# Attention and block-quantised FFN on one core: probability products one cycle behind the scores, later inversion of the denominators, other order of loads

## The diff under test

- TensorE issues the scores of cycle j + 1 ahead of the transposes of cycle j, and the products of cycle j follow after other work; transposes and products of the last cycle of a pair go into the next step, behind its first scores.
- ScalarE copies the even groups of transposed probabilities and VectorE the odd ones (they exchange).
- ScalarE inverts the denominators of pair i - 1 after its copy of the first output half in the third cycle of step i; VectorE multiplies by them at the end of the step. The output projection of pair i - 1, its residual and its statistics move to the start of step i + 1, except for the last pairs.
- Transposes of x and of the context are made two pairs ahead, at the end of a step; the prologue makes those of pairs 0 and 1.
- SyncE spills K of the next pair and loads a context ahead of the eight output moves; in the prologue both spills go out before the gathers. x beyond the first four sequences is loaded in three parts on that queue (2, 2 and 8 sequences) and no longer by one load from ScalarE's queue; `fc_rows` is loaded in step 0.

`slot(h)` equals `h` with the constants of this kernel.

```diff
@@ -288,21 +293,28 @@
                                      oT[lo:lo + HD, :, :, :, :].rearrange("p j b k r -> p (j b k r)"))\
                           .then_inc(sm["o_moved"], 16)
+            def load_x(first, n):
+
+                sp.dma_start(X[:, first:first + n, :], x_v[:, first:first + n, :]).then_inc(sm["x_in"], 16)
+
             spill(0, 0)
+            spill(0, 1)
             gather(0, 0, 0)
-            spill(0, 1)
+            spill_v(0)
             gather(0, 0, 1)
-            spill_v(0)
             gather_v(0, 0)
-            sp.dma_start(fc_rows[:, :, :], w_fc.rearrange("(a p) e -> p a e", p=P)).then_inc(sm["fc_in"], 16)
+            load_x(4, 2)
 
             def step(i, par):
+                if ahead(i):
+                    spill(i + 1, 0)
+                if ahead2(i):
+                    load_ctx(i + 2, par)
+                if type(i) is int and i == 0:
+                    sp.dma_start(fc_rows[:, :, :], w_fc.rearrange("(a p) e -> p a e", p=P)).then_inc(sm["fc_in"], 16)
                 if from_step(i, 1):
                     move_out(i - 1)
                 if ahead(i):
-                    spill(i + 1, 0)
-                    if type(i) is not int or i < NPAIR - 2:
-                        load_ctx(i + 2, par)
                     gather(i + 1, 1 - par, 0)
                     spill(i + 1, 1)
                     gather(i + 1, 1 - par, 1)
@@ -314,6 +326,10 @@
                 if ahead(i):
                     spill_v(i + 1)
                     gather_v(i + 1, 1 - par)
+                if type(i) is int and i == 0:
+                    load_x(6, 2)
+                if type(i) is int and i == 1:
+                    load_x(8, 8)
 
             steps(sp, step)
             move_out(NPAIR - 1)
...
@@ -376,7 +392,8 @@
             act.wait_ge(sm["bias_scaled"], 1)
             copy_proj(0, 1)
             copy_w(2)
-            act.dma_start(X[:, 4:B, :], x_v[:, 4:B, :]).then_inc(sm["x_in"], 16)
+            copy_tx(1)
+            copy_tc(1)
...
-            def copy_odd(i, j):
-                act.wait_ge(sm["t_done"], GROUPS * i + 2 * j + 2)
-                nc.scalar.copy(probT[:, 1, :, :].rearrange("p g t -> p (g t)"), probT_b[1][:, :])\
-                    .then_inc(sm["odd_copied"], 1)
+            def copy_even(i, j):
+                act.wait_ge(sm["t_done"], GROUPS * i + 2 * j + 1)
+                nc.scalar.copy(probT[:, 0, :, :].rearrange("p g t -> p (g t)"), probT_b[0][:, :])\
+                    .then_inc(sm["even_copied"], 1)
...
             def step(i, par):
-                if ahead(i):
-                    copy_tc(i + 1)
+                if from_step(i, 1):
+                    copy_even(i - 1, 3)
+                exps(i, 0)
+                exps(i, 1)
                 if from_step(i, 1):
                     copy_out(i - 1, 1)
-                exps(i, 0)
-                exps(i, 1)
                 if ahead(i):
                     copy_proj(i + 1, 0)
-                copy_odd(i, 0)
-                if ahead(i):
-                    copy_tx(i + 1)
-                if from_step(i, 1):
-                    invert(i - 1)
+                copy_even(i, 0)
                 exps(i, 2)
                 exps(i, 3)
                 if ahead(i):
                     copy_proj(i + 1, 1)
                 if is_last(i):
                     copy_weights(0)
-                copy_odd(i, 1)
+                copy_even(i, 1)
                 exps(i, 4)
                 exps(i, 5)
                 copy_out(i, 0)
+                if from_step(i, 1):
+                    invert(i - 1)
                 if is_last(i):
                     copy_weights(1)
-                copy_odd(i, 2)
-                if is_last(i):
-                    copy_weights(2)
+                copy_even(i, 2)
                 exps(i, 6)
                 exps(i, 7)
                 if is_last(i):
+                    copy_weights(2)
                     copy_weights(3)
-                copy_odd(i, 3)
+                if ahead2(i):
+                    copy_tx(i + 2)
+                    copy_tc(i + 2)
 
             steps(act, step)
+            copy_even(NPAIR - 1, 3)
             copy_out(NPAIR - 1, 1)
...
             def step(i, par):
-                if ahead(i):
-                    power1(i + 1)
+                if ahead2(i):
+                    power1(i + 2)
+                if type(i) is int and i == 1:
+                    round_off(0, fc_rows, fc_q)
+                if from_step(i, 2):
+                    power2(i - 2)
+                if is_last(i):
+                    round_off(1, pj_rows, pj_q)
                 if from_step(i, 2):
                     round_rows(i - 2)
-                if type(i) is int and i == 1:
-                    round_off(0, fc_rows, fc_q)
-                if is_last(i):
-                    round_off(1, pj_rows, pj_q)
-                if from_step(i, 1):
-                    power2(i - 1)
...
@@ -608,7 +627,7 @@
                 if type(p) is int and p < 2:
                     dve.wait_ge(sm[f"x{p}_in"], 16)
                 else:
-                    dve.wait_ge(sm["x_in"], 16)
+                    dve.wait_ge(sm["x_in"], 16 * p - 16 if type(p) is int and p < 4 else 48)
                 for b in range(2):
                     V.bn_stats(st1[:, b, :], X[:, bass.ds(2 * p + b, 1), :].rearrange("p o e -> p (o e)"))\
                         .then_inc(sm["bn1"], 1)
@@ -647,6 +666,8 @@
                 .then_inc(sm["consts"], 1)
             dve.wait_ge(sm["bias_in"], 64)
             V.tensor_scalar(bias_q[:, :], bias[:, 1, :], SCALE, None, ALU.mult).then_inc(sm["bias_scaled"], 1)
+            stats1(1)
+            norm1(1)
             copy_v(0)
 
             def bias_parts(n):
...
@@ -771,55 +792,56 @@
 
             def step(i, par):
                 zero = type(i) is int and i == 0
-                if ahead(i):
-                    stats1(i + 1)
                 if is_last(i):
                     round_weights(1, 2)
                 maxes(i, 0)
                 maxes(i, 1)
+                if from_step(i, 1):
+                    copy_odd(i - 1, 3)
+                if is_last(i):
+                    round_weights(1, 3)
+                if ahead2(i):
+                    stats1(i + 2)
+                if from_step(i, 2):
+                    residual(i - 2)
+                if zero:
+                    permute_wp()
+                    bias_parts(0)
+                maxes(i, 2)
+                maxes(i, 3)
+                copy_odd(i, 0)
+                if ahead2(i):
+                    norm1(i + 2)
+                if zero:
+                    bias_parts(1)
+                    copy_wp()
+                    bias_parts(2)
+                    round_weights(0, 0)
+                maxes(i, 4)
+                maxes(i, 5)
+                copy_odd(i, 1)
                 if ahead(i):
-                    norm1(i + 1)
+                    copy_v(i + 1)
                 if from_step(i, 2):
                     quantise(i - 2)
                 if zero:
-                    permute_wp()
-                    bias_parts(0)
-                copy_even(i, 0)
-                if is_last(i):
-                    round_weights(1, 3)
-                maxes(i, 2)
-                maxes(i, 3)
-                if zero:
-                    bias_parts(1)
-                copy_even(i, 1)
-                if zero:
-                    copy_wp()
-                    bias_parts(2)
-                    round_weights(0, 0)
-                if from_step(i, 1):
-                    normalise(i - 1)
-                maxes(i, 4)
-                maxes(i, 5)
-                if zero:
                     round_weights(0, 1)
-                copy_even(i, 2)
-                if ahead(i):
-                    copy_v(i + 1)
-                if zero:
                     round_weights(0, 2)
                 if type(i) is int and i == 1:
                     round_weights(1, 0)
-                if type(i) is int and i == 1:
                     round_weights(1, 1)
                 maxes(i, 6)
                 maxes(i, 7)
-                copy_even(i, 3)
+                copy_odd(i, 2)
                 if zero:
                     round_weights(0, 3)
                 if from_step(i, 1):
+                    normalise(i - 1)
+                if is_last(i):
                     residual(i - 1)
 
             steps(dve, step)
+            copy_odd(NPAIR - 1, 3)
             quantise(NPAIR - 2)
...
@@ -854,8 +876,12 @@
             def trans_x(p):
 
                 pe.wait_ge(sm["xn_ready"], 2 * p + 2)
-                if type(p) is not int or p:
-                    pe.wait_ge(sm["tc_copied"], p + 1)
+                if type(p) is int and p == 1:
+                    pe.wait_ge(sm["tx_copied"], 1)
+                if type(p) is int and p == 2:
+                    pe.wait_ge(sm["wT_out"], 4)
+                if from_step(p, 4):
+                    pe.wait_ge(sm["y_copied"], p - 3)
```

(76 more changed lines are left out.)

## The computation

```python
def _L0_xattn_ref(q, k, v, Wq, bq, Wk, bk, Wv, bv, Wp, bp):
    qh = q @ Wq.T + bq                      # q is the normalised x, k and v are ctx
    kh = k @ Wk.T + bk
    vh = v @ Wv.T + bv
    qh = qh.reshape(B, N_HEADS, Sq, HEAD_DIM)   # no transpose: a "head" is 8 tokens,
    kh = kh.reshape(B, N_HEADS, Skv, HEAD_DIM)  # its 128 rows are 16 channels each
    vh = vh.reshape(B, N_HEADS, Skv, HEAD_DIM)
    scores = jnp.einsum('bhqd,bhkd->bhqk', qh, kh) * scale
    scores = jnp.where(causal, -jnp.inf, scores)
    attn = jax.nn.softmax(scores, axis=-1)
    out = jnp.einsum('bhqk,bhkd->bhqd', attn, vh).reshape(B, S, E)
    return out @ Wp.T + bp

def _L0_ffn_ref(x, w_fc, b_fc, w_proj, b_proj):
    h = lowprec_linear(x, w_fc, b_fc, 3, 32)    # blocks of 32 share an exponent, 3 mantissa bits
    h = jax.nn.gelu(h, approximate=False)
    return lowprec_linear(h, w_proj, b_proj, 3, 32)

x = x + _L0_xattn_ref(_layernorm(x), ctx_1024, ctx_1024, ...)
x = x + _L0_ffn_ref(_layernorm(x), ...)
```

## The kernel as it stood

| what | before |
|---|---|
| time, median of 3 | 350.84 us (350.59 to 351.45) |
| time of the profiled execution | 352.52 us |
| its span in the profile | 350.7 us |
| mean granted TensorE clock, share of full | 0.851 |
| busy: TensorE, VectorE, ScalarE, GpSimd | 272.3, 210.3, 180.3, 72.9 us |
| 170 to 197 us (one step): TensorE, VectorE, ScalarE | 23.42, 16.19, 16.23 us |
| 271 to 350 us (the tail): TensorE, VectorE, ScalarE | 58.84, 68.21, 43.95 us |
| first score products of the eight steps (L943 in the chain) | 35.01, 63.82, 94.45, 123.78, 154.27, 181.30, 208.44, 239.31 us |
| largest shares of the chain that ended last | TensorE 37%, VectorE 20%, DMA 12%, SyncE's queue 11%, ScalarE 10% |

### One profiled run, no edit

How to read it: one execution, slowest core, us unless ns; L and a number is a source line. 1 busy time by engine, 2 the same in 40 slices (tenths; PEclk the granted TensorE clock), 3 DMA queues, 4 the chain that set the end, 5 groups by cost and what they waited for, 6 DMA issues and landing times.

```text
span 350.7 us, 6322 instructions
## 1 busy us (share of the span) xinstructions
PE 272.3 (78%) x2128; PEld 191.2 (55%) x2128; DVE 210.3 (60%) x419; ACT 180.3 (51%) x455; POOL 72.9 (21%) x70
## 2 busy tenths in 40 slices
PE   2821996988795995997898799596998797787763
PEld 1610774666564764775676576374665364454542
DVE  6020358826773392466466467247645899999990
ACT  2210455457355665445755755545566463676642
POOL 5000000400010010011001002000500444666654
PEclk9985599589997898699899899678559698899988
DMA  7394756484457257447556644625200400000001
GB/s 214 69 222 77 153 104 171 61 88 92 89 64 115 66 67 98 80 60 85 95 90 76 103 84 62 80 58 75 35 3 3 58 0 30 32 32 30 30 30 60
DMA packets 153845, 26.65 MB, mean 76 GB/s; under 512 B 134996, under 2 KB 153568, under 8 KB 153824
## 3 DMA queue, kind: packets, MB, share of 16 engines
q1 hardware_dynamic: 151184, 23.75, 41.1%
q10 hardware_dynamic: 2640, 2.62, 2.6%
HBM read 13.77 MB, written 8.39 MB: 63 GB/s over the span
## 4 chain that ended last, share of the span: by engine, by line
PE 37%; DVE 20%; DMA 12%; SPq 11%; ACT 10%; issue 7%; POOL 1%; DVEq 0%; ACTq 0%; POOLq 0%
SPq L287 10%; PE bank L943 9%; PE bank L954 8%; DMA oden<-oT 7%; DVE h_amax L830 5%; ACT prob L386 5%; DMA scratch<-full 4%; PE bank L937 4%; PE bank L966 3%; PE bank L901 3%; DVE h_exp L156 3%; PE bank L981 3%; PE bank L892 3%; DVE h_mag L159 2%; DVE hrn L839 2%
## 5 line engine op out<-in xcount | busy, mean ns | idle before, releaser
L386 ACT ACTIVATE prob<-bank,negm 128x128 f32<-128x128 f32 x256 | 69.5, 383 | 43.2 <-DVE negm L683 43.2
L954 PE MATMUL bank<-ident_f,prob 128*128 128x128 f32 x256 | 46.2, 321 | 30.5 <-ACT prob L386 30.3
L688 DVE COPY probT<-bank 128x512 f32<-128x512 f32 x32 | 22.1, 690 | 75.6 <-PE bank L954 75.6
L683 DVE TENSOR_REDUCE negm<-bank 128x4 f32<-128x512 f32 x64 | 41.2, 686 | 33.2 <-PE bank L943 33.1
L954 PEld LDWEIGHTS bank<-ident_f,prob 128*128 128x128 f32 x256 | 33.8, 162 | 41.9 <-ACT prob L386 40.4
L943 PEld LDWEIGHTS bank<-k_mem,q_mem 16*128 16x128 f32 x512 | 37.2, 218 | 17.7 <-issue 17.7
L943 PE MATMUL bank<-k_mem,q_mem 16*128 16x128 f32 x512 | 44.0, 318 | 0.0
L525 POOL TENSOR_TENSOR rs<-ve,neg_half 128x2 f32<-128x2 f32 x8 | 5.5, 692 | 154.6 <-DVE ve L731 154.6
L567 POOL TENSOR_TENSOR hq<-hrn,h_mag 128x1024 bf16<-128x1024 f32 x16 | 30.7, 1920 | 27.3 <-DVE hrn L839 27.3
L937 PE MATMUL bank<-mask,ident_b 128*128 128x512 bf16 x64 | 23.6, 458 | 13.2 <-DMA q_mem<-scratch 13.0
L392 ACT COPY probT<-bank 128x512 f32<-128x512 f32 x32 | 19.5, 610 | 16.0 <-PE bank L954 15.4
(11 more groups left out here) (108 smaller groups left out, 438.0 us busy)
## 6 DMA issues: line engine op xcount, KB each, us to landing
scratch<-full SPq DMA_DIRECT2D x16, 256.0 KB, 5.0
oden<-oT SPq DMA_DIRECT2D x64, 64.0 KB, 2.9
k_mem<-scratch SPq DMA_DIRECT2D x32, 64.0 KB, 2.3
q_mem<-scratch SPq DMA_DIRECT2D x32, 64.0 KB, 2.3
scratch_v<-vrow SPq DMA_DIRECT2D x16, 128.0 KB
V<-scratch_v SPq DMA_DIRECT2D x16, 128.0 KB, 3.5
out<-res SPq DMA_DIRECT2D x16, 128.0 KB, 1.7
X<-in_x ACTq DMA_DIRECT2D x1, 1536.0 KB, 9.4
```

The lines of the kernel that those rows point to most:

```text
L386: ins = nc.scalar.activation(prob[:, k % 4, g, :], score_b[k % 2][:, g * P:(g + 1) * P], ACT.Exp, bias=negm[:, k % 2, g:g + 1])
L683: V.tensor_reduce(negm[:, k % 2, :], score_b[k % 2][:, :].rearrange("p (g t) -> p g t", g=4), axis=AX.X, op=ALU.max, negate=True).then_inc ...
L954: ins = T.transpose(probT_b[k % 2][:, g * P:(g + 1) * P], prob[:, k % 4, g, :], ident_f[:, :])
```

## On the chip

The edit cost 2.1% of the run time.

The changed kernel takes 358.1 us (median of 10, 354.9 to 364.61) against 350.9 us for the kernel before, measured in turn; the ratio is 1.0208, with a 95% interval of 1.016 to 1.0256. It is slower, by 1.6 to 2.6%. That range includes two runs in a slower state of the chip, which the ratio leaves out. The profiled execution took 360.19 us with a span of 358.4 us, against 350.7 us before, at a mean granted TensorE clock of 0.822 (before 0.851).

What follows compares the result with a forecast made beforehand. With no engine full, the prediction moved ScalarE's wait for the output moves away and took SyncE's queue as the next limit. From 350.8 us it subtracted 5 for six steps and 6 for the start: 340 us, range 324 to 351.

Steps and rivals of the forecast that it cites:

- The start: Prologue: the q spill loses the load of x as neighbour and goes out before the K gather, about -6 us.
- The inversion two cycles later: ScalarE's inversion of denominators, taken two score cycles later, no longer waits for the moves; seven steps give at most 25 us.
- The slip of the q path behind the moves: SyncE's queue: the eight moves (5.78 us) before the K gather make q spill and q gather slip about 3.9 us.
- The K spill "stays near 8.8 us after the step's first scores": Each loop step: the K spill's start was taken to stay near 8.8 us after the step's first scores.
- The step of 28.3 us: Loop step length taken as 28.3 us, 27 where moves overlap the context load better; over six steps -5 us.
- the sum's own figure: Loop step: q gather starts about 24.6 us in and lands near 28.5 us, about the old period of 29.2.
- The other way named: SyncE's queue holds six steps at 30.5 us, +8, and the weights' rounding eats the start's gain: 354 us; slower 0.19.

## Review

### Why the prediction of 340 us was wrong

Forecast were 340 us, faster with a chance of 0.74; measured were 358.1 us, 2% slower.

The main cause: in the changed kernel each step is bound by a path through device memory (K spill, K gather, q spill, q gather, next scores), and the change put both TensorE's late work and the issue of the eight output moves on that path. With the products of the last score cycle pushed into the next step, behind its transposes and an output projection, K is projected late and its spill leaves 11.6 us into the step and not 10.1 (this and the following are means of six steps). The spill lands 4.6 us later, but the K gather stands in SyncE's queue behind the moves' issue (5.8 us in the step looked at) and begins 8.8 us after the spill and not 5.5. The q gather so starts at 27.6 us and not 22.5. In the kernel before the step had gone on for 3.0 us after the q gather's landing; the change used up this slack and 2.0 us more, and each of these six steps of the changed kernel ends within 0.1 us of the landing. Six steps grew from 29.3 to 31.3 us, +12.0 us, and the prologue's gain of 6.2 us didn't cover it. What shows it: with the transposes of the last cycle again in their own step, their products right behind the next step's first scores, and the moves ahead of the K spill, all the rest of the change kept, the kernel took 332.1 us, 5% less than before; with the moves behind the spill and nothing else different, 345.1 us.

Point by point:

- The start, foretold as -6 us, because the q spill loses the load of x as a neighbour and goes out ahead of the K gather: right, the q spill took 4.8 us and not 9.2, and the first scores came at 27.82 and not 34.00 us, -6.2.
- The inversion two cycles later, "where the moves have long landed", which was to free at most 25 us of waits: wrong. The wait of 25.5 us at the inversion went, but the moves themselves now began 14.0 us into the step where they had begun at 3.9, and ScalarE waited 14.8 us for them at the copy of the first output half.
- The slip of the q path behind the moves, foretold as 3.9 us because their issue would stand between the K spill and the K gather: right in mechanism and nearly in size, 3.2 us (8.77 against 5.55).
- The K spill "stays near 8.8 us after the step's first scores": this is the step that failed. Counted from the same score products it left at 10.7 us on the mean of six steps (9.0 to 11.6), and this is 1.9 of the 3.0 us by which the step was longer than forecast. The transposes and the output projection were placed ahead of the K projection, and their cost, at the low clock, wasn't in the sum.
- The step of 28.3 us: chosen below the sum's own figure (a landing at 28.5 us, "about the old period of 29.2"), by a discount for an overlap of moves and context load that no row showed. The sum also ends at the landing, though about 1.0 us for the mask's two matmuls lies between it and the next step's first score products, from which it counts. The measured 31.3 us lies above both.
- The other way named, the queue holding each step at 30.5 us, was the right mechanism and 0.8 us short. That its 354 us come within about 4 us is partly luck: they don't follow from its terms (350.8 + 8 is 358.8 with the start's gain lost, 352.8 with it), and the start's gain was not lost: step 0 took 28.85 us where it had taken 28.76.
- A term that was left out: the clock. By the run without the moves (below) it is most of the reason why the late work counted. In the changed kernel TensorE waits for q ahead of six steps (19.3 us, besides 7.0 at the start), was busy for only 1.8 to 2.0 us of the last 8 in three steps looked at, and the granted clock was 0.50 to 0.52 (1.2 GHz) in the first five us of every step, where five of eight began at 1.00 before. So the work ahead of the K projection ran at half speed (four matmuls of the output projection took 1.91 us and not 1.03). What that is worth shows in the run with the moves left out (331.2 us), which has the same order on TensorE: a step that began at 1.00 spilled K at 8.5 us and took 24.1, three at 0.50 to 0.52 spilled it at 11.2 to 12.7 and took 27.4 to 27.8. The Trainium skill, "TensorE: Matmul & The Clock Gate", section "HAM oscillation — how this bites in real kernels", describes a kernel in which a DMA wait in every tile makes every tile start at the low clock; the changed kernel's trace agrees, with 0.50 to 0.52 at each step's start. That the wait for q causes it here, and so renews itself, isn't shown: in the run without the moves three steps that began 0.6 to 1.0 us after the q gather's landing, and so without that wait, were granted 0.50 to 0.52 too.

What didn't explain it alone: which engine issues the moves. With GpSimd issuing them on a queue of its own the kernel still took 354.6 us: the gather no longer stood behind their issue, but in five of six steps the moves ran beside the spill, which then took 7.6 to 8.2 us to land and not 4.6. Nor the order in SyncE's queue alone: with the moves ahead of the spill again, and nothing else undone, it took 356.9 us, since the moves then can't start before about 9 us in five of six steps. How much an early K spill would bring by itself stays open: the run with the K projection moved forward took 355.1 us, but its K copy was held by the exponentials ahead of it.

### What to carry to other kernels

When a wait is moved away, look for the next path that closes the loop, and write its sum down in full, with every piece of work that the change puts ahead of its first link; don't discount that sum for an overlap that no row shows. A transfer issued while its queue has little else to do is cheap: the moves of the kernel before held the K spill back by 1.8 to 3.2 us after the K copy. Between two links of the critical path the same moves cost their issue time, and on another engine's queue they cost about as much by running beside the spill. The same change with its late piece of work put back in its old slot was a gain of 5% in place of a loss of 2%.

### What was not expected of the hardware

- The eight moves of 64 KB delayed the gather behind a spill of 256 KB by about the same time in two different ways. Issued by SyncE behind the spill, they left its landing at 4.6 us and held the gather back in the queue, to 8.8 us after the spill. Issued by GpSimd, they left the queue free, but the spill beside them took 7.6 to 8.2 us to land in five of six steps.
- Issuing a load of 256 KB right behind the spill took 2.1 us of queue time, and 5.77 us while another queue's moves were running.
- TensorE's clock at the start of a step could differ with the same program and about the same idle time ahead of it: without the moves TensorE was busy for 5.83 of the 8 us ahead of one step and for 5.85 ahead of the next, and the first was granted 1.00 in its first five us, the second 0.50. That set the K spill at 8.5 and 12.7 us.
